# Attention with 257 keys: the context shifted by its last row before keys and values

**Profile.** The page is one execution under the profiler, slowest core; times in us unless marked ns, Lnnn a source line. Parts: engine busy times, 40 slices in busy tenths (PEclk is TensorE's granted clock), DMA queues, the critical chain, the costliest instruction groups (busy, mean ns, idle before and its releaser), DMA issues.

```text
span 226.1 us, 6349 instructions
## 1 busy us (share of the span) xinstructions
PE 209.1 (92%) x2123; PEld 175.8 (78%) x2123; DVE 150.7 (67%) x505; ACT 140.9 (62%) x440; POOL 127.2 (56%) x267
## 2 busy tenths in 40 slices
PE   6789999999999999999987889799999999999970
PEld 6567777777677777777765686589999999999870
DVE  2789769778687777869757677874445565556702
ACT  2488897888898898888885634753224444444300
POOL 2675384475657645452346547537777777773322
PEclk9999999999999999999999999999999999999998
DMA  6888215060330930000000001702212221221063
GB/s 181 299 265 302 89 33 202 3 232 3 99 138 3 301 119 0 4 4 0 4 0 3 1 3 46 156 15 47 56 48 51 55 42 42 45 35 36 2 188 94
DMA packets 12849, 18.37 MB, mean 81 GB/s; under 512 B 1919, under 2 KB 8451, under 8 KB 12818
## 3 DMA queue, kind: packets, MB, share of 16 engines
q1 hardware_dynamic: 10946, 14.77, 20.2%
q0 software_dynamic: 1440, 2.65, 5.8%
q10 hardware_dynamic: 432, 0.54, 0.7%
HBM read 14.27 MB, written 4.01 MB: 81 GB/s over the span
## 4 chain that ended last, share of the span: by engine, by line
PE 80%; DVE 6%; DMA 5%; POOL 3%; issue 2%; ACT 1%; POOLq 1%; SPq 0%; DVEq 0%
PE bank L1067 18%; PE bank L855 12%; PE bank L845 10%; PE bank L827 9%; PE bank L887 8%; PE bank L1078 8%; PE bank L829 6%; DMA pt_sb<-planes 2%; PE bank L1016 2%; PE bank L864 2%; DMA vec_sb<-vectors 2%; PE bank L1054 1%; DMA planes<-y_sb,y_row 1%; DVE neg_max L1227 1%; POOL u_x L560 1%
## 5 line engine op out<-in xcount | busy, mean ns | idle before, releaser
L679 ACT ACTIVATE p_sb<-bank,neg_max 128x257 f32<-128x257 f32 x128 | 59.1, 475 | 15.8 <-DVE neg_max L1227 15.8
L1227 DVE TENSOR_REDUCE neg_max<-bank 128x1 f32<-128x257 f32 x128 | 46.6, 417 | 6.4 <-PE bank L845 6.0
L688 ACT ACTIVATE pt_sb<-bank 128x512 f32<-128x512 f32 x64 | 35.0, 612 | 0.6 <-PE bank L855 0.6
L512 POOL TENSOR_TENSOR o_half<-o_masked 128x64 f32<-128x64 f32 x32 | 10.2, 320 | 44.0 <-DVE o_masked L1256 44.0
L855 PE MATMUL bank<-ident,p_sb 128*128 128x128 f32 x256 | 33.2, 273 | 0.0
L1067 PE MATMUL bank<-slot_ft,w_now 128*128 128x128 f32 x240 | 30.9, 276 | 0.0
L1521 DVE TENSOR_TENSOR hid_ft<-silu_sb,bank 128x512 f32<-128x512 f32 x23 | 15.8, 687 | 20.4 <-PE bank L1067 14.5
L1067 PEld LDWEIGHTS bank<-slot_ft,w_now 128*128 128x128 f32 x240 | 29.1, 192 | 0.2 <-issue 0.2
L855 PEld LDWEIGHTS bank<-ident,p_sb 128*128 128x128 f32 x256 | 29.0, 141 | 0.3 <-issue 0.3
L571 POOL DMA_INDIRECT slot_sb<-table,slot_row x23 | 22.6, 982 | 10.7 <-issue 8.9
L597 POOL DMA_INDIRECT planes<-y_sb,y_row x21 | 21.5, 1022 | 11.5 <-DVE y_sb L1502 5.9
(11 more groups left out here) (215 smaller groups left out, 354.7 us busy)
## 6 DMA issues: line engine op xcount, KB each, us to landing
w_sb<-w SPq DMA_DIRECT2D x8, 512.0 KB, 4.7
ctx_sb<-ctx_keys SPq DMA_DIRECT2D x7, 512.0 KB, 4.2
wo_sb<-wo SPq DMA_DIRECT2D x8, 256.0 KB, 5.2
planes<-zero_rows SPq DMA_DIRECT2D x2, 512.0 KB, 6.8
pt_sb<-planes SPq DMA_DIRECT2D x4, 256.0 KB, 4.9
table<-rows_tok SPq DMA_DIRECT2D x4, 195.0 KB, 4.3
out<-norm_tok SPq DMA_DIRECT2D x2, 256.0 KB, 2.4
x_tok<-x SPq DMA_DIRECT2D x1, 448.0 KB, 4.9
```

The costliest lines, as they stand in the source:

```text
L679: act.activation(p_sb[b % 2][:, g, :], s_bank[g][:, 0:SKV], ACT.Exp, bias=neg_max[b % 2][:, g:g + 1], accum_out=sum_last[:, 0, b, g:g + 1] ...
L688: act.activation(pt_sb[b % 2][:, t, :], pt_bank[t][:], ACT.Copy).then_inc((pt0_ready, pt1_ready)[t], 1)
L1227: dve.tensor_reduce(neg_max[b % 2][:, g:g + 1], s_bank[g][:, 0:SKV], AX.X, ALU.max, negate=True).then_inc(max_ready, 1)
```

**Old kernel.**

| | before |
|---|---|
| median of three executions | 228.21 us (227.81 to 228.25) |
| profiled execution, device time | 227.94 us |
| its span, first to last instruction | 226.1 us |
| PE, PEld busy | 209.1, 175.8 us |
| DVE, ACT, POOL busy | 150.7, 140.9, 127.2 us |
| share of PE in the chain that ended last | 80% |

**Computes.**

```
x = x + xattn(layernorm(x), ctx, ctx)        # the stage that the change touches
x = x + attn(layernorm(x))                   # a gated mixing of neighbouring rows
x = x + ffn(layernorm(x))                    # 8 experts, 2 for each token

def xattn(query, key, value):                # x (32, 32, 128), ctx (32, 257, 128), 16 heads of 8
    q = query @ wq.T + bq
    k = key @ wk.T + bk                      # key = value = ctx, 257 rows in each batch
    v = value @ wv.T + bv
    attn = softmax(q k^T / sqrt(8))          # over 257 keys
    return (attn v) @ wo.T + bo
```

**Patch.** The softmax's weights add up to one, so a row that is taken from every context row comes back, multiplied by the value weights, as one vector for each batch that is added at the end. The changed kernel subtracts each batch's last context row from its 256 other rows before keys and values are made. The last key is then the bias alone, the same for all batches, and the last value is zero; the scores change by a constant in each row, which the softmax cancels. The row sum still covers all 257 keys.

- Subtracting: batch 0 by DVE before the loop, all others by POOL (`shift_ctx`, 128x256 each, in place), three of them before `expert_constants`, and in step b that of batch b + 4. The keys' products wait for it (`ctx_shifted`) instead of for the transfer.
- Last key: DVE writes the bias into the 257th column of the four `kv_sb` buffers once, before the loop. `last_key`, `k_last`, `keep_last`, `sum_last[1]`, `scale_last` and the second half of the scales go, with one of the two small products (L940) and one of the two copies by ACT.
- Spread: 4 products of 128 columns; POOL's diagonals are 512 columns instead of 1024. For the last tile POOL and DVE make 256 columns each, instead of 512 each.
- `finish_tile` adds `last_out` (last row times value weights, plus the value bias) to `keys_part`.

```diff
+            def shift_ctx(b):
+
+                i, k = b // BPT, b % BPT
+                pool.wait_ge(ctx_in[i % CTX_BUFS], 16 * (i // CTX_BUFS + 1))
+                rows = ctx_sb[i % CTX_BUFS][:, k, :]
+                pool.tensor_tensor(rows, rows, last_sb[:, b:b + 1].to_broadcast([128, KEYS]), ALU.subtract
+                                   ).then_inc(ctx_shifted, 1)
...
-            pool.wait_ge(kl_ready, 1)
-            last_key(0)
-            last_key(1)
+            pool.wait_ge(last_in, 16)
+            for b in range(1, SHIFT_AHEAD):
+                shift_ctx(b)
             expert_constants()
             pool.wait_ge(masks_ready, 2)
             for b in range(B + 2):
-                if b + 2 < B:
-                    last_key(b + 2)
-                if 1 <= b <= B:
-                    keep_last(b - 1)
+                if b + SHIFT_AHEAD < B:
+                    shift_ctx(b + SHIFT_AHEAD)
                 if b % BPT == 1 and b + BPT < B:
                     queries(b // BPT + 1)
...
                 if b == 0:
-                    pe.wait_ge(ctx_first_in, 16)
+                    pe.wait_ge(first_ctx_shifted, 1)
                 else:
-                    pe.wait_ge(ctx_in[i % CTX_BUFS], 16 * (i // CTX_BUFS + 1))
+                    pe.wait_ge(ctx_shifted, b)
...
                 for g in range(G):
-                    last = pe.matmul(o_bank[SQ * g:SQ * (g + 1), 128:128 + 2 * 128], head_rows[:].rearrange("p j d -> p (j d)"),
-                                     scale_rows[:, :, :, g, :], start=True, stop=True)
+                    last = pe.matmul(o_bank[SQ * g:SQ * (g + 1), 128:256], head_rows[:].rearrange("p j d -> p (j d)"),
+                                     scale_rows[:, :, g, :], start=True, stop=True)
...
             head_statistics(0)
+            for n in range(KV_BUFS):
+                last = dve.tensor_copy(kv_sb[n][:, 0, KEYS:SKV], vec_sb[:, V_BK])
+            last.then_inc(last_key_ready, 1)
+            dve.wait_ge(last_in, 16)
+            dve.wait_ge(ctx_first_in, 16)
+            dve.tensor_scalar(ctx_sb[0][:, 0, :], ctx_sb[0][:, 0, :], last_sb[:, 0:1], None, ALU.subtract
+                              ).then_inc(first_ctx_shifted, 1)
             head_statistics(1)
...
-                    if finished is not None and g == 0:
-                        scale_last(finished)
                     if finished is not None and g == 2:
                         scale_keys(finished)
...
             def finish_tile(i):
 
                 dve.wait_ge(spread_read, i + 1)
-                dve.scalar_tensor_tensor(out=att_ft[:, tile(i)], in0=last_part[:], scalar=vec_sb[:, V_BV],
-                                         in1=keys_part[:], op0=ALU.add, op1=ALU.add).then_inc(att_ready, 1)
+                dve.wait_ge(kl_ready, 1)
+                shape = [128, BPT, SQ]
+                dve.tensor_tensor(att_ft[:, tile(i)].rearrange("p (k q) -> p k q", q=SQ),
+                                  keys_part[:].rearrange("p (k q) -> p k q", q=SQ),
+                                  last_out[:, BPT * i:BPT * (i + 1)].unsqueeze(2).to_broadcast(shape), ALU.add
+                                  ).then_inc(att_ready, 1)
```

More of the change, by code:

```diff
@@ L69 @@
 KV_BUFS, CTX_BUFS = 4, 3
+SHIFT_AHEAD = 4
 EARLY = 2
@@ L115, in build @@
         qbd_sb = [sb(f"qbd_sb{n}", [128, BPT, J, SQ]) for n in range(2)]
[L116 to L117 removed]
+        last_out = sb("last_out", [128, B])
         ctx_sb = [sb(f"ctx_sb{n}", [128, BPT, KEYS]) for n in range(CTX_BUFS)]
@@ L123, in build @@
         pt_sb = [sb(f"pt_sb{n}", [128, 2, G * 128]) for n in range(2)]
-        sum_last = sb("sum_last", [128, 2, B, G])
+        sums = sb("sums", [128, B, G])
         o_masked = [sb(f"o_masked{n}", [128, J, SQ]) for n in range(2)]
@@ L127, in build @@
         o_ft = sb("o_ft", [128, TOK])
-        scales = sb("scales", [128, 2, BPT * G])
-        scale_rows = sb("scale_rows", [128, 2, BPT, G, SQ])
-        last_part = sb("last_part", [128, 128])
+        scales = sb("scales", [128, BPT * G])
+        scale_rows = sb("scale_rows", [128, BPT, G, SQ])
         keys_part = sb("keys_part", [128, 128])
@@ L216, in build @@
         planes_added, sum_ready, out_done = sem("planes_added"), sem("sum_ready"), sem("out_done")
-        kv_done, kv_ready, kv_bias_ready, k_last_ready, qbd_ready = (
-            sem(n) for n in ("kv_done", "kv_ready", "kv_bias_ready", "k_last_ready", "qbd_ready"))
+        kv_done, kv_ready, kv_bias_ready, last_key_ready, qbd_ready = (
+            sem(n) for n in ("kv_done", "kv_ready", "kv_bias_ready", "last_key_ready", "qbd_ready"))
+        ctx_shifted = sem("ctx_shifted")
         scores_done, max_ready, probs_ready, pt_done, pt0_ready, pt1_ready = (
             sem(n) for n in ("scores_done", "max_ready", "probs_ready", "pt_done", "pt0_ready", "pt1_ready"))
-        last_kept, pv_done, o_masked_ready, o_half_ready, o_added = (
-            sem(n) for n in ("last_kept", "pv_done", "o_masked_ready", "o_half_ready", "o_added"))
+        pv_done, o_masked_ready, o_half_ready, o_added = (
+            sem(n) for n in ("pv_done", "o_masked_ready", "o_half_ready", "o_added"))
         masks_ready, scales_ready, scale_rows_ready, spread_done, spread_read, att_ready = (
@@ L668, in _ @@
             act.wait_ge(kl_done, 1)
-            act.activation(k_last[:], s_bank[0][:, 0:B], ACT.Identity, bias=vec_sb[:, V_BK])
-            act.activation(v_last[:], s_bank[0][:, B:2 * B], ACT.Copy).then_inc(kl_ready, 1)
+            act.activation(last_out[:], s_bank[0][:, 0:B], ACT.Identity, bias=vec_sb[:, V_BV]).then_inc(kl_ready, 1)
             def softmax(b):
@@ L835, in scores @@
                 pe.wait_ge(kv_ready, b + 1)
-                pe.wait_ge(k_last_ready, b + 1)
+                pe.wait_ge(last_key_ready, 1)
                 if b < BPT:
@@ L939, in _ @@
             pe.wait_ge(last_in, 16)
-            pe.matmul(s_bank[0][:, 0:B], w_sb[:, W_K], last_sb[:], start=True, stop=True)
-            pe.matmul(s_bank[0][:, B:2 * B], w_sb[:, W_V], last_sb[:], start=True, stop=True).then_inc(kl_done, 1)
+            pe.matmul(s_bank[0][:, 0:B], w_sb[:, W_V], last_sb[:], start=True, stop=True).then_inc(kl_done, 1)
             head_queries(0, pt_bank[1][:, 0:128])
@@ L1259, in scale_tile, with scale_keys @@
             def scale_tile(i):
-                dve.wait_ge(last_kept, BPT * (i + 1))
+                dve.wait_ge(probs_ready, G * BPT * (i + 1))
                 if i >= 1:
                     dve.wait_ge(scale_rows_ready, i)
[L1264 to L1269, removed]
-                dve.wait_ge(spread_done, i + 1)
[L1272 to L1275, removed]
-                                  v_last[:, BPT * i:BPT * (i + 1)].unsqueeze(2).to_broadcast(shape), ALU.mult)
-            def scale_keys(i):
+                dve.reciprocal(scales[:], sums[:, BPT * i:BPT * (i + 1), :].rearrange("p k g -> p (k g)")
+                               ).then_inc(scales_ready, 1)
+            def scale_keys(i):
+                dve.wait_ge(spread_done, i + 1)
                 dve.wait_ge(o_added, BPT * (i + 1))
@@ L1292, in spread_last @@
                 dve.wait_ge(spread_done, NT - 1)
-                shape = [128, BPT * G, SQ]
-                dve.tensor_tensor(scale_rows[:, 1, :, :, :].rearrange("p k g q -> p (k g) q"),
-                                  scales[:, 1, :].unsqueeze(2).to_broadcast(shape),
+                k = slice(BPT // 2, BPT)
+                shape = [128, BPT // 2 * G, SQ]
+                dve.tensor_tensor(scale_rows[:, k, :, :].rearrange("p k g q -> p (k g) q"),
+                                  scales[:, BPT // 2 * G:BPT * G].unsqueeze(2).to_broadcast(shape),
                                   query_ident[:].unsqueeze(1).to_broadcast(shape), ALU.mult).then_inc(last_rows_ready, 1)
```

21 lines of the change are left out of this document (6 added, 15 removed).

**Effect.** Run time went down by 1.1%.

The changed kernel took 225.83 us (median of four, 224.69 to 226.81) beside 228.23 us for the kernel before: ratio 0.989, 95% interval 0.985 to 0.994. Two more sets of six runs gave ratios of 0.986 (0.983 to 0.990) and 0.986 (0.981 to 0.992). By these ratios it is 2.4 to 3.1 us faster; the medians lie 2.4, 3.1 and 4.2 us apart. The forecast was 226.5 us in a range of 225.6 to 227.9.

A forecast was written before the change was run, and what follows sets the result against it. PE was taken to bound the loop; -1.4 (loop) + 0.1 (start) - 0.2 (step 31) - 0.2 (last tile) = -1.7 us from the profiled 227.94 us, with the median 0.27 us higher, gave 226.5 us, range 225.6 to 227.9.

The forecast's parts named there:

- Which engine bounds the loop: Loop: PE's pieces touch, so a microsecond off PE is one off the end while DVE and ACT keep up.
- The spread's size: Seven spreads in the loop: 0.45 us each becomes 0.25, saving 0.20 us a tile, 1.4 us (1.05 to 1.6).
- Is it kept?: Scores behind a spread: DVE comes 0.2 us nearer as PE does, so the gain stays; otherwise up to 0.1 us a tile.
- Rival (2): Loop and end: DVE and ACT gain too, 0.1 us a tile more and the end's full bounds, 225.6 us; chance 0.08.
- POOL: POOL in each batch: subtraction of 0.65 us, net +0.05 us against 1.41 us of waiting; cost 0.
- rival (3): Keys' product in each batch: PE waits for a POOL subtraction of 2.0 us or more; 229.3 us at 2.1; chance 0.10.
- The start: Before the loop: DVE's added copies and pass might meet POOL's product; +0.1 us (0 to +0.35).
- rival (4): Start: DVE's pass and POOL's product exclude each other in full, 226.7 us; chance 0.66 together with the forecast.
- The last batches: End of the loop and last tile: -0.2 us in step 31 and -0.2 us at the last tile.
- step 31: Without DVE's `last_part` ahead of it, `keys_part` comes 0.20 us sooner: -0.2 us (0 to -0.28).
- the last tile: `keys_part` waits for `o_ft`, starting 0.18 us sooner, and the final sum saves 0.06: -0.2 us (0 to -0.5).
- The sum: Whole kernel: loop, start and end terms together -1.7 us, giving 226.5 us.

The follow-up runs named there:

- before_narrow: The kernel before with only its spread narrowed from 256 to 128 columns on PE, last key's share left out; 227.43 us, ratio 0.993.
- after_part: The changed kernel with a 128x128 product put back on DVE between the first two maxima of each tile's last batch; 226.15 us.
- again: The changed kernel run once more without any edit; 225.37 us.
- again2: The changed kernel run once more without any edit, on another set's chip; 225.07 us.
- after_wide: The changed kernel with its spread back at 256 columns, the second 128 being zeros; 226.94 us, ratio 0.992.

**Why the prediction was right, and where it was off.**

The time of the first set lies in the range, and the mechanism was the one forecast. That the median came within 0.7 us of the forecast is in part luck, since the range missed the two later sets by 0.2 and 0.5 us on its lower side.

**Which engine bounds the loop**: right. Halving PE's columns took off 1.52 us from the kernel before and putting them back cost 1.45 in the changed one.

**The spread's size**: 0.20 us a tile was forecast, 1.4 for seven; measured 0.21, about 1.5. The new piece is 0.22 us: the columns alone set it, and the values' product (0.30 by its pace) was the wrong neighbour, as the choice near the half assumed.

**"Is it kept?"**: yes, but the term stopped there. The stretch shrank by 2.19 us, 0.7 more than the columns. Rival (2) named this gain at 0.1 us a tile and gave it 0.08; its reason, relief of DVE between the maxima, is measured at 0.05 us in all. The part that is traced, 0.2 us, comes from the copy on POOL and ACT's wait on it, costed at nothing because POOL had time. Another 0.3 us is the piece near 94 us, and some 0.2 us aren't traced. This is the term that was mis-sized: 1.4 us forecast for the loop, 2.2 measured.

**POOL**: the subtraction is 0.613 us (0.65 forecast) and costs nothing, as forecast. The deciding point of rival (3), "2.0 us for a subtraction before POOL holds PE", was wrong. It came from an average over 86 us. With three subtractions, about 2.0 us with their waits, where the rival had put the edge, the kernel lost 7.6 us, through the spread's diagonals and not through the keys; at two its loop lost nothing. So the cover was thinner than claimed, and the rival's 0.10 rested on a wrong margin, though the change stayed clear of it.

**The start**: +0.1 us was forecast. Where the clock stayed up, the first scores came at 10.54 and 10.43 us beside before's 10.47, so the work itself cost less than 0.1 us. DVE's five instructions ran from 5.93 to 6.59 us and the second statistics began at 6.59, sooner than before's 6.64. POOL's product beside them was not held:

```profile
6.09 0.58 POOL L407 TENSOR_TENSOR rstd<-var_eps,minus_half 128x1 f32<-128x1 f32 x1 [3.80 <-DVE var_eps L1180]
6.24 0.35 DVE L1209 TENSOR_SCALAR ctx_sb<-ctx_sb,last_sb 128x256 f32<-128x256 f32 x1
6.59 0.68 DVE L1172 BATCH_NORM_STATS2 stats<-x_tok 128x6 f32<-128x128 f32 x3
```

The two overlap for 0.35 us and neither grew (0.59 and 0.35 in the earlier trace rows). The Trainium skill, "SBUF — State Buffer", section "Who interferes with whom", lets a VectorE instruction with one SBUF input exclude GpSimd's only in a mode that uses both ports. Here it didn't, and no run shows which mode it ran in. So rival (4) falls. At the last tile DVE's product has both inputs in SBUF, and there the trace agrees that the two meet: POOL's 256 columns took 0.85 us beside it, against 0.61 for the subtraction of as many columns in the loop. But the 0.24 us between them are less than the 0.38 us for which DVE's still ran when POOL's began, so a wait for the whole of it isn't what the trace shows.

What the start did cost in the first profile, 0.85 us up to the first scores and 1.18 up to the fourth, was the clock. The prediction allowed 0.35 us at most and didn't speak of the clock, which falls in kernels of the old form as well (before_narrow).

**The last batches**: -0.2 in step 31, measured 0.20 by after_part, and PE's wait for `keys_part` is 0.43 us there, as forecast. -0.2 at the last tile: both together are 0.42 us by the table, and `keys_part` waits for `o_ft` as said.

**The sum**: -1.7 forecast. Between profiles with the clock up it is 223.6 - 226.1 = -2.5 us of span for again (222.5 for again2, with more of the last stage's scatter). The loop's 0.8 us beyond its term is the 0.8 between them.

**What to carry to other kernels.**

Where one engine's pieces touch in the chain, price a cut there by that engine's pieces. Work that goes on neighbouring engines can be worth a little as well even where they have time: here a copy on POOL with ACT's wait for it was worth 0.2 us over 28 batches. The slack of an engine that feeds the bound is that of its busiest stretch, backlog included; an average over the loop overstates it. Before a difference below 1% is explained, look at the granted clock in the first microseconds of each profile, and take a stretch that leaves the start out.

**What the runs showed of the hardware.**

- Eight recorded matmuls of 128 rows, 32 outputs and 256 columns, in four groups of outputs, take 0.43 us in after_wide's chain (0.45 to 0.50 in the loop of the kernel before), and 0.22 us with 128 columns in the changed kernel's (0.24 to 0.28 in before_narrow's). In the changed form that is 54 and 27 ns each, in proportion to the columns.
- An early idleness of PE of 1.31 us or more, ahead of the first real product, went with a clock at 0.50 for about 3.4 us afterwards, in seven profiles out of eleven with ten warming products, and none of 1.20 us or less did; with 14 of them neither of two profiles had it, and a mean clock as low as in those seven stands in one of 18 executions instead of 31 of 77. The rows can't tell more than that these go together.
- POOL's product of 256 columns took 0.85 us beside a DVE product whose two inputs are in SBUF (0.42 us). POOL's subtraction of as many columns took 0.61 us in the loop; the same product by itself was not recorded at this width, and a straight line through its 512 columns (1.05 us) and 1024 (1.92 us) gives an estimate of 0.62.
